# Attention plus recurrent layer on eight cores: the LayerNorm apply of the attention part goes from GpSimd to ScalarE

**Profiler page.** One profiled execution on the slowest core, in us unless ns is written; L12 is line 12 of the kernel. 1 busy time (PEld: TensorE's weight loads), 2 busy tenths in 40 slices (PEclk: granted clock), 3 DMA queues, 4 the chain that ended last, 5 costly groups with the idle time before them and its releaser, 6 DMA issues.

```text
span 6557.8 us, 85333 instructions; the slowest of 8 cores (6518.4 to 6557.8 us)
## 1 busy us (share of the span) xinstructions
PE 4455.4 (68%) x31972; PEld 2750.8 (42%) x31972; DVE 2212.8 (34%) x4162; ACT 1425.5 (22%) x2602; POOL 486.7 (7%) x399
## 2 busy tenths in 40 slices
PE   3868768586867768586867758586733313999954
PEld 1435344443434343443434344443411102888821
DVE  2232424333232423333242433323222233333378
ACT  1132121403122130413222140412200012222200
POOL 3010101101010100101010110101000011000022
PEclk9768778686878878687877868687855556999977
DMA  5010101101010110101010110101012132000034
GB/s 109 1 62 1 61 18 44 61 1 62 1 62 1 61 37 26 62 1 62 1 62 6 57 56 7 62 1 62 1 67 71 64 124 95 14 14 14 19 140 157
DMA packets 95071, 299.15 MB, mean 46 GB/s; under 512 B 14800, under 2 KB 14800, under 8 KB 94672
## 3 DMA queue, kind: packets, MB, share of 16 engines
q1 hardware_dynamic: 90000, 285.30, 13.1%
q0 software_dynamic: 4672, 8.39, 0.8%
HBM read 268.49 MB, written 33.55 MB: 46 GB/s over the span
## 4 chain that ended last, share of the span: by engine, by line
PE 56%; DVE 15%; DMA 9%; ACT 8%; issue 7%; POOL 3%; SPq 1%; DVEq 1%; ACTq 0%; POOLq 0%
PE PA L445 14%; PE PB L462 14%; PE PB L780 5%; PE PB L523 5%; PE PB L769 5%; ACT ex L559 4%; PE PB L488 3%; PE PA L539 3%; PE PA L656 3%; DMA xt<-xg 2%; DVE of L591 2%; PE PA L603 1%; DMA va<-alns 1%; POOL x_ L315 1%; DVE rb L584 1%
## 5 line engine op out<-in xcount | busy, mean ns | idle before, releaser
L559 ACT ACTIVATE ex<-PA 128x1024 bf16<-128x1024 f32 (+15 forms) x1024 | 623.6, 625 | 2705.7 <-PE PA L549 2656.3
L445 PE MATMUL PA<-lnf,wk_sb 128*128 128x512 bf16 x4096 | 930.9, 392 | 36.5 <-ACT of L335 36.5
L462 PE MATMUL PB<-wv_sb,lnf 128*128 128x512 bf16 x4096 | 898.6, 383 | 0.0
L445 PEld LDWEIGHTS PA<-lnf,wk_sb 128*128 128x128 bf16 x4096 | 410.0, 100 | 553.6 <-issue 120.4
L523 PE MATMUL PB<-ex,va 128*65 128x256 bf16 (+15 forms) x4096 | 483.9, 243 | 215.9 <-ACT ex L559 146.1
L462 PEld LDWEIGHTS PB<-wv_sb,lnf 128*128 128x128 bf16 x4096 | 403.6, 99 | 492.4 <-issue 39.4
L452 DVE CAST kf<-PA 128x512 bf16<-128x512 f32 x512 | 354.1, 692 | 680.5 <-PE PA L445 680.5
L539 PE MATMUL PA<-qf,kf 128*128 128x256 bf16 (+15 forms) x4096 | 512.6, 255 | 22.0 <-DVE qf L499 22.0
L470 DVE CAST va<-PB 128x1024 bf16<-128x1024 f32 x256 | 314.1, 1227 | 590.5 <-PE PB L462 590.5
L584 DVE CAST rb<-PB 64x1024 bf16<-64x1024 f32 x64 | 77.8, 1216 | 1162.8 <-PE PB L577 1162.8
L523 PEld LDWEIGHTS PB<-ex,va 128*65 128x65 bf16 x4096 | 304.9, 119 | 259.5 <-issue 248.4
(11 more groups left out here) (116 smaller groups left out, 4763.2 us busy)
## 6 DMA issues: line engine op xcount, KB each, us to landing
xt<-xg SPq DMA_DIRECT2D x128, 512.0 KB, 4.6
xt<-xm SPq DMA_DIRECT2D x96, 512.0 KB, 4.9
ex<-xg SPq DMA_DIRECT2D x64, 512.0 KB, 4.9
of<-xg SPq DMA_DIRECT2D x64, 512.0 KB, 4.8
va<-alns SPq DMA_DIRECT2D x64, 256.0 KB, 5.4
va<-ln2s SPq DMA_DIRECT2D x32, 512.0 KB, 3.8
alns<-ex SPq DMA_DIRECT2D x32, 256.0 KB, 2.0
ln2s<-va SPq DMA_DIRECT2D x16, 512.0 KB, 3.0
```

The costliest lines, as they stand in the source:

```text
L445: P.op("tensor", lambda t, dmc=dmc, hp=hp, g4=g4, po=po: t.matmul(PA[:, po:po + 512], wk[:, 1024 * dmc + 128 * hp: 1024 * dmc + 128 * (hp ...
L462: P.op("tensor", lambda t, dmc=dmc, kt=kt, hf=hf, po=po: t.matmul(PB[:, po + 512 * hf: po + 512 * (hf + 1)], lnf[:, 2048 * dmc + 128 * kt: ...
L559: P.op("scalar", lambda s, vs=vs, slot=slot, idx=idx: s.activation(sub3(ex, 1024 * (idx % 2) + vs, [256, 4], [1, 256 - vs]), sub3(PA, slot ...
```

**Old kernel.**

| what | value |
|---|---|
| time, median | 6536.88 us |
| the profiled execution's own time, its span | 6559.33 us, 6557.8 us |
| spans of the eight cores | 6518.4 to 6557.8 us |
| busy: PE, DVE, ACT, POOL | 68%, 34%, 22%, 7% of the span |
| normalizing a tile on GpSimd (L315) | 288 times, 1197 ns each |
| load of a row tile (xt<-xg, 512 KB) | 4.6 us from issue to landing |
| second LayerNorm stage, transposes (L720) | 256 times, 306 ns each |
| chain of waits, share: PE, DVE, DMA, ACT, issue, POOL | 56, 15, 9, 8, 7, 3% |

**Computes.**

```python
# x: 16 sequences of 2048 rows of 1024, float32
def _layernorm(x, eps=1e-5):
    return (x - mean(x)) / sqrt(var(x) + eps)

x = x + _layernorm(attention(_layernorm(x)))       # 16 heads of 64, causal
x = x + _layernorm(recurrent(_layernorm(x)))

def recurrent(x, ...):                             # scan over the 16 sequences
    ft = sigmoid(xt @ wf.T + c @ uf.T + bf)
    it = sigmoid(xt @ wi.T + c @ ui.T + bi)
    gt = tanh(xt @ wc.T + c @ uc.T + bc)
    c = ft * c + it * gt
    h = tanh(x @ wo.T + c_final @ uo.T + bo)
```

**Modification.** In the LayerNorm stage of each batch, the normalized tile is written on ScalarE as `rs*x + (nm*rs)`, with the product `nm*rs` as a small ScalarE instruction ahead of it. In the second LayerNorm stage the normalized tile, its eight transposes and the PSUM tile are float32, where they were bfloat16; the copy to SBUF still writes bfloat16.

```diff
     if pend is not None:
         pend()
-    P.wait("gpsimd", "ve_rs")
-    P.wait("gpsimd", "te_T", max(P.v("te_T") - 1, 0))
-    P.op("gpsimd", lambda g, lt=lt: g.tensor_scalar(
-        lt, xt, nm[:, 0:1], rs[:, 0:1], ALU.add, ALU.mult),
+    b2 = B["sq1"][par4]
+    P.wait("scalar", "ve_rs")
+    P.op("scalar", lambda sc, b2=b2: sc.activation(
+        b2[:], nm[:], AF.Identity, scale=rs[:, 0:1]), inc="se")
+    P.wait("scalar", "se")
+    P.wait("scalar", "te_T", max(P.v("te_T") - 1, 0))
+    P.op("scalar", lambda sc, lt=lt, b2=b2: sc.activation(
+        lt, xt, AF.Identity, bias=b2[:, 0:1], scale=rs[:, 0:1]),
         inc="gp_lnapply")
...
-            ltb = B["lt"].ap().bitcast(BF16)[:, 0:1024]
-            P.op("gpsimd", lambda g, nm=nm, rs=rs, ltb=ltb: g.tensor_scalar(
-                ltb, B["x1"][:], nm[:, 0:1], rs[:, 0:1],
+            P.op("gpsimd", lambda g, nm=nm, rs=rs: g.tensor_scalar(
+                B["lt"][:], B["x1"][:], nm[:, 0:1], rs[:, 0:1],
                 ALU.add, ALU.mult), inc="gp_lnapply")
...
-                P.op("tensor", lambda t_, ch=ch, po=po, ltb=ltb, PAb=PAb:
-                     t_.transpose(
-                         PAb[:, po + 128 * ch:po + 128 * (ch + 1)],
-                         ltb[:, 128 * ch:128 * (ch + 1)], B["identb"][:]),
-                     inc="te_T" if ch == 7 else None)
+                P.op("tensor", lambda t_, ch=ch, po=po: t_.transpose(
+                    PA[:, po + 128 * ch:po + 128 * (ch + 1)],
+                    B["lt"][:, 128 * ch:128 * (ch + 1)], identf[:]),
+                    inc="te_T" if ch == 7 else None)
...
-                    sub3(PAb, po, [128, 8], [1, 128])),
+                    sub3(PA, po, [128, 8], [1, 128])),
```

More of the change, by code:

```diff
@@ L716, in emit_ffn, with evac @@
             po = 1024 * par
-            PAb = PA.ap().bitcast(BF16)
             for ch in range(8):
-                P.op("tensor", lambda t_, ch=ch, po=po, ltb=ltb, PAb=PAb:
-                     t_.transpose(
-                         PAb[:, po + 128 * ch:po + 128 * (ch + 1)],
-                         ltb[:, 128 * ch:128 * (ch + 1)], B["identb"][:]),
-                     inc="te_T" if ch == 7 else None)
-            def evac(po=po, st=st, t=t, PAb=PAb):
+                P.op("tensor", lambda t_, ch=ch, po=po: t_.transpose(
+                    PA[:, po + 128 * ch:po + 128 * (ch + 1)],
+                    B["lt"][:, 128 * ch:128 * (ch + 1)], identf[:]),
+                    inc="te_T" if ch == 7 else None)
+            def evac(po=po, st=st, t=t):
                 P.wait("scalar", "te_T")
                 P.wait("scalar", "st_l2", 16 * t)
-                P.op("scalar", lambda sc, po=po, st=st, PAb=PAb: sc.copy(
+                P.op("scalar", lambda sc, po=po, st=st: sc.copy(
                     sub3(B["l2"][0], 128 * st, [256, 8], [1, 128]),
-                    sub3(PAb, po, [128, 8], [1, 128])),
+                    sub3(PA, po, [128, 8], [1, 128])),
                     inc="ve_l2")
```

**Predicted.** Taken as bound: the four-slot load ring before, ScalarE after. From 2.28 to 2.72 us a tile, 0.44 us x 18 tiles plus about 1 us, 9 us x 16 = 144 us, gave 6680 us, 8 times in 10 between 6610 and 6760.

**Effect.** The edit cost 6.3% of the run time.

The kernel after takes 1.0628 times as long as the one before (95% interval 1.0589 to 1.0667); its two fastest runs took 6941.33 us and 6945.42 us, against 6536.85 us. That is slower by about 405 us, outside the predicted range of 6610 to 6760 us. The profiled execution has a span of 6941.7 us, with all eight cores between 6926.5 and 6941.7 us.

A forecast was written before the change was run, and what follows sets the result against it.

The forecast's parts named there:

- what a batch's LayerNorm stage loses by sixteen: Each batch's LayerNorm stage: nothing overlaps it, so its loss reaches the end sixteen times; 9 us x 16 = 144 us.
- the ring of load slots: LayerNorm stage before: four slots (load 4.6 us, statistics, Ln, Exp, 1.2 us GpSimd, next load) bound a tile at 2.28 us.
- 1.41 + 0.35 + 0.91 = 2.67 us a tile: LayerNorm stage after: ScalarE's need per tile, above 2.28, so ScalarE becomes the limit; 2.72 taken with load jitter.
- 9 us a batch: LayerNorm stage: 0.44 us x 18 tiles = 8 us, plus about 1 us at its end, a copy ahead of the last apply.
- where 0.35 was taken: Small product on ScalarE: 0.3 to 0.4 us to the start of the next instruction, as the Ln takes.
- 1.013 and 0.91 were taken from a copy: Apply on ScalarE: costs what a 1024-wide copy costs, 1013 ns, so 0.91 us to the next start.
- the other three: ScalarE before: Exp 0.39 us after the Ln, copy 0.11 us later, next Ln 0.91 us later, 1.41 in all.
- the float32 transposes cost nothing: Second LayerNorm stage: transposes longer, but the copy waited for them only 2.1 us in 32 tiles; nothing to 3 us added.
- The path named for the other side: LayerNorm stage: small product 0.25 us, loads sooner, 2.57 us a tile; loss about 100 us, 6637 us; within 2%: 0.43.

**Why the direction was right and the size wrong.**

**The main cause.** The change drew a loop between the engines tight, from one round for two tiles to one round for every tile. The PSUM copy of a tile waits for the transposes of the tile after it; with the apply of that later tile on ScalarE too, and ahead of the copy in program order, each tile pays in a row: the apply, the transposes, the copy, the small product. That is 3.95 us a tile against 2.28 before. Before, with the apply on GpSimd, the same wait closed a round of 4.29 us that carried the stage two tiles on. With the copy waiting only for its own tile's transposes, and nothing else changed, a tile took 2.96 us and the kernel 6714 us instead of 6941 us; a batch went from 317.92 to 302.53 us, against 292.16 before the change. So about 60% of the loss (15.4 of 25.8 us a batch on core 3; 227 of 405 us in the times) is this wait, and about 40% (10.4 us) stays as work that ScalarE now has to do.

**Right: nothing hides this stage, and the loads stop being its limit.** The prediction multiplied what a batch's LayerNorm stage loses by sixteen, and that held: 25.8 x 16 = 412 us on one core, against 405 us in the times. It also expected that the ring of load slots (load, statistics, apply, next load into the same slot) would no longer be the limit, and in the steady rounds it was not: the loads landed sooner afterwards, 3.9 us against 4.6. That this ring bounded the stage before was nearly the whole of it: with each copy of the kernel before waiting only for its own tile, the chain of waits ran through the loads, and the steady pace changed by less than 1%; but with the longer wait in place, part of that chain ran through the two-tile round.

**Wrong: ScalarE's instructions were added up as if none of them waited.** The prediction took 1.41 + 0.35 + 0.91 = 2.67 us a tile for the five instructions, and counted 9 us a batch. It gave the copy no time to wait, without a reason. But the copy's wait takes the semaphore's value at the time it is written down, and that includes the transposes of the following tile. The profile before showed this already: a copy out of PA with the idle time "0.38 <-PE PB", released by transposes into the other buffer. ScalarE stood idle for the transposes ahead of 221 of the 288 copies then, mostly for 0.4 to 0.9 us, but this cost little: the same shorter wait put into the kernel before brings only 18 to 26 us. The step that failed was to treat that wait as unchanged, although the change put its producer, the apply, on the engine that waits. The missing term is 3.95 - 2.96 = 0.99 us a tile. A further Ln per tile, put into ScalarE's gap ahead of the copy, cost nothing measurable (6946.04 us against 6941.33 to 6950.3 us), and moving the copy behind the apply gave 3.16 us a tile and 6740.94 us; both say that the order and the wait set the pace, not the amount of work.

**Mis-sized: the two new instructions.** Without the wait ScalarE needed 2.96 us a tile, not 2.67. The small product took 0.45 us to the start of the apply that needs it, where 0.35 was taken. The apply took 1.242 us, and 1.14 to the next start, where 1.013 and 0.91 were taken from a copy. The copy has no per-partition scale or bias, and the apply has both; they also differ in where and in what type they read, and no run takes these apart. The Trainium skill, "ScalarE: Activation LUTs", section "What ACT_TABLE_LOAD costs", says that an activation with immediate scale and bias takes 186 ns + 0.833 ns an element and each pointer operand adds about 93 ns. By that the apply would be an estimated 1.225 us; the trace has 1.242 and agrees within 2%. These two terms are 0.33 us a tile against the 0.29 missed, as the other three were a little shorter than taken. Measured by the batch they matter less: 10.4 us lost without the wait, against the 9 us that were forecast. That these are so close is in part luck. The forecast counted 0.44 us for each of 18 tiles; only 14 run at the steady pace, and those lost 0.73 us each (from 31.5 to 41.8 us in all).

**Right: the float32 transposes cost nothing.** In the second LayerNorm stage they nearly doubled TensorE's time (32.4 to 62.1 us busy), but the copy waits for them 2.8 us in 32 tiles, and from its first to its last addition the stage takes 250.1 us against 249.5. The copy comes after the next tile's Exp, and by then even the longer transposes are done.

**The path named for the other side.** The prediction's case for a loss within 2%, a tile of 2.57 us, needed the small product to cost 0.25 us. It cost 0.45 us instead, and that path had no term for the loop either.

**What to carry to other kernels.**

When a piece of work moves to another engine, list every wait of that engine between two instances of the piece, and ask whether what it waits for depends on the piece itself. If it does, the moved work joins a loop. Then count the time of a whole round and how many tiles one round advances (here 4.29 us for two tiles before, 3.95 us for one after), and not the added busy time. Look at waits written without a number in software-pipelined code: a postponed copy that takes the semaphore's latest count waits for the newest tile, and the profile shows it as a copy that is released by work on another buffer. A short idle time ahead of such an instruction says little of what the wait will cost once more of its producers stand behind it on the same engine.

**What the runs showed of the hardware that was not expected.**

- A ScalarE activation of 128x1024 from SBUF with per-partition scale and bias took 1.242 us, a copy of the same size out of PSUM 1.013 us. Of the 128x1 ones, Ln and the small product, with a per-partition operand, took 0.28 to 0.30 us, and Exp, without one, 0.20 us.
- Two independent 128x1 activations in a row start 0.18 us apart (the further Ln and the one behind it), while one that needs the result of the one before starts 0.30 to 0.45 us after it. A small instruction costs more as a link of a chain than as work.
- Eight float32 transposes of 128x128 took 1.94 us in the second LayerNorm stage, eight bfloat16 ones 1.01 us, both at a granted clock of 0.50 (1.2 GHz).
